# A decoder layer on eight cores: row scales applied by GpSimd from a copy by ScalarE, the last out-projection started three chunks early, the last probabilities and the last h shared with VectorE

## What was changed

The row-scale multiply goes from VectorE to GpSimd. GpSimd is given SBUF operands: ScalarE copies the spread scales and the unnormalised outputs together (up to 128x512 in place of 128x256), and the PSUM bank is free after that copy. The space for the copy is a part of cv, later of sx. `row_scales` runs in the slot itself, after its first cell. The last cross out-projection does its bias and three of its four chunks before slot 24 begins. In the last group-tile, the probabilities of heads 2 and 3 are subtracted by VectorE. For MLP tiles 0 and 1 the maximum of h is one reduction over all four quarters; for tile 3 VectorE rounds quarters 1 and 3. For the last tile the row maximum before quantisation is found from the maximum and the minimum of the rows before the layer norm. The tables that place projections, weight loads and MLP chunks, and the order of the calls in a slot on VectorE, GpSimd and ScalarE, are changed as well. The first load of x goes ahead of the bias load.

```diff
--- before.py
+++ after.py
@@ -40,31 +40,32 @@
 EARLY = 2
 CELLS = 2 * HG
 NS = SLOTS
-TAIL = LAG + NS + 2
+TAIL = LAG + NS + 1
+DVE_QUARTERS = (1, 3)
 
 PIECES = F * D // (P * 512)
 BATCH = 4
 LOADS = 3 * PIECES // BATCH
 
...
-
-W_ABS_AT = (-2, -1, 1, 1, 2, 3, 3, 4, 4, 5, 5, 6)
-W_ABS, W_SUM, W_QUANT = -2, 8, 10
+QKV_NORM = (-3, 1, 6, 8)
+
+W_ABS_AT = (-1, 0, 1, 2, 2, 3, 4, 4, 5, 5, 6, 6)
+W_ABS, W_SUM, W_QUANT = -1, 7, 10
 
...
 
-MLP_QUARTERS = (((16, True), (16, False), (16, False), (17, False)), ((18, False), (19, True), (19, False), (20, True)),
-                ((21, False), (22, False), (22, False), (23, False)), ((26, True), (27, True), (27, True), (28, True)))
+MLP_QUARTERS = (((16, True), (16, True), (16, False), (17, False)), ((19, True), (19, True), (19, True), (19, True)),
+                ((22, True), (22, False), (22, False), (23, True)), ((26, True), (26, False), (26, False), (27, False)))
 MLP_TURN = MLP_DOWN = (18, 21, 24, 28)
 
...
@@ -140,6 +141,16 @@
     return t == NT - 1
 
 
+def by_dve(m, j):
+
+    return m == NS - 1 and j in (2, 3)
+
+
+def whole(t):
+
+    return t < NT - 2
+
+
 def mlp_turn(s):
 
     return [t for t in range(NT) if MLP_TURN[t] == s]
...
@@ -152,15 +163,15 @@
 
 
 PROJECTIONS = (
-    (-3, 0, "self_qk", 0, 0), (-3, 0, "self_qk", 0, 1), (-3, 6, "cross_kT", 0),
-    (-3, 7, "self_v", 0), (-1, 0, "self_kT", 0), (-1, 1, "self_qT", 0),
-    (-1, 3, "self_qk", 1, 0), (0, 3, "self_qk", 1, 1), (1, 7, "self_kT", 1),
-    (1, 7, "self_qT", 1), (3, 5, "self_qk", 2, 0), (3, 6, "self_qk", 2, 1),
-    (3, 7, "self_v", 1), (6, 1, "cross_v", 0), (6, 3, "self_kT", 2),
-    (6, 3, "cross_v", 1), (6, 5, "self_qT", 2), (7, 1, "cross_kT", 1),
-    (7, 2, "self_qk", 3, 0), (7, 5, "cross_kT", 2), (7, 7, "self_qk", 3, 1),
-    (7, 7, "self_v", 3), (8, 1, "cross_kT", 3), (8, 4, "cross_v", 2),
-    (8, 6, "self_v", 2), (8, 7, "cross_v", 3), (9, 6, "self_kT", 3),
+    (-3, 0, "self_qk", 0, 0), (-3, 0, "self_qk", 0, 1), (-3, 4, "self_v", 0),
+    (-2, 2, "cross_kT", 0), (-2, 4, "self_qT", 0), (-2, 5, "self_kT", 0),
+    (0, 2, "self_qk", 1, 1), (0, 4, "self_qk", 1, 0), (1, 4, "self_v", 1),
+    (2, 2, "self_kT", 1), (2, 4, "self_qT", 1), (3, 5, "self_qk", 2, 0),
+    (4, 0, "cross_v", 1), (5, 4, "cross_v", 2), (6, 0, "self_qk", 2, 1),
+    (6, 3, "self_qk", 3, 0), (6, 4, "cross_kT", 1), (6, 4, "self_qk", 3, 1),
+    (7, 1, "cross_kT", 2), (7, 5, "self_kT", 2), (7, 7, "self_qT", 2),
+    (8, 0, "cross_v", 0), (8, 2, "cross_kT", 3), (8, 3, "self_v", 2),
+    (8, 4, "cross_v", 3), (8, 4, "self_v", 3), (9, 5, "self_kT", 3),
     (9, 6, "self_qT", 3),
 )
...
@@ -181,19 +192,19 @@
         u[2].append(("cross_qT", cross_q_tile(s)))
     t = cross_out_tile(s)
     if t is not None:
-        u[0 if t == NT - 1 else 5 if t == cross_tile(s) else 0].append(("cross_out", t))
+        u[1 if t == NT - 1 else 5 if t == cross_tile(s) else 2].append(("cross_out", t))
     if x1_tile(s) is not None:
-        u[1].append(("feed", "x1", x1_tile(s)))
+        u[0].append(("feed", "x1", x1_tile(s)))
     if self_tile(s) is not None:
         u[3].append(("self_out", self_tile(s)))
     if x2_tile(s) is not None:
-        u[5 if x2_tile(s) == NT - 1 else 3].append(("x2T", x2_tile(s)))
-    for early, cell in ((True, 3), (False, 5)):
+        u[7 if x2_tile(s) == NT - 1 else 3].append(("x2T", x2_tile(s)))
+    for early, cell in ((True, 2), (False, 6)):
         for t, n in mlp_chunk(s, early):
             u[cell] += [("gate", t, n), ("up", t, n)]
     for t in mlp_turn(s):
         for n in range(NF):
-            u[3 + n].append(("hT", t, n))
+            u[4 + n].append(("hT", t, n))
     for t in mlp_down(s):
         u[7].append(("down", t))
     for k, f in enumerate(feeds(s)):
...
 
+        def spread(s):
+
+            return cv[:, NT - 1, :, :].rearrange("p h d -> p (h d)") if s < LAG + 2 else sx[0][:, 0, :]
+
...
                             sp.dma_start(dst, src).then_inc(part_out[which][j], step(f"part_out{which}_{j}", (u, r), 16))
 
+                    pending = list(fs)
+                    load_feed(pending.pop(0))
                     sp.dma_start(ball, bias_rows).then_inc(bias_raw, 16)
-                    pending = list(fs)
                     sp.dma_start(gcol[:], gcol_in).then_inc(cols_in, 16)
                     sp.dma_start(ccol[:], ccol_in).then_inc(cols_in, 16)
-                    load_feed(pending.pop(0))
                     for c in range(NC):
                         sp.dma_start(wa[:, c, :], wa_in[c]).then_inc(wa_loaded[c], 16)
...
@@ -708,8 +729,8 @@
 
                     def bank_free(s):
 
-                        if on(s - 3) or on(s - LAG - 3):
-                            pe.wait_ge(norm, upto("norm", s - 1))
+                        if on(s - 4) or on(s - LAG - 4):
+                            pe.wait_ge(r_read, upto("r_read", s - 2))
 
                     def probs(s, which, j):
...
                         pe.wait_ge(turned_read, upto("turned_read", (which, m, HG - 1)))
-                        bank_free(s)
+                        bank_free(s + int(which == "self") + int(which == "cross"))
                         if m % NG == 0 and which == "self":
                             pe.wait_ge(shared_read, upto("shared_read", (("self_v", m // NG), 0)))
                         if m == 0 and which == "cross":
                             for t in range(NT):
...
                         for k, n in ((0, m), (1, c)):
                             if on(n):
                                 for j in range(HG):
-                                    mm = pe.matmul(out_ps[(s - 1) % 2][j * HD:(j + 1) * HD, (2 + k) * P:(3 + k) * P],
+                                    mm = pe.matmul(out_ps[s % 2][j * HD:(j + 1) * HD, (2 + k) * P:(3 + k) * P],
                                                    rr[:, k, j:j + 1].to_broadcast([P, HD]), ident[:], start=True, stop=True)
                         mm.then_inc(r_full, step("r_full", s))
 
...
@@ -837,6 +858,20 @@
                             mm = pe.matmul(shared_ps[C.bank[("down", t)]][:], hT[:, c, :], wdT[:, c, :], start=c == 0, stop=c == KF - 1)
                         return mm
 
+                    def out_projection(u, chunks):
+
+                        kind, ps = u[0], shared_ps[C.bank[u]]
+                        w, b, k, lag = (woT, D, 1, LAG) if kind == "cross_out" else (wproj, 0, 0, 0)
+                        if 0 in chunks:
+                            freed(pe, u)
+                            if u[1] == 0:
+                                pe.wait_ge(wo_in if k else wproj_in, 16)
+                            pe.matmul(ps[:], ones16[64:67, :], bias16[64:67, b:b + D], start=True, stop=False)
+                        for c in chunks:
+                            pe.wait_ge(norm, upto("norm", NG * u[1] + c + 2 + lag))
+                            mm = pe.matmul(ps[:], oT[:, k, (c + lag) % NG, :], w[:, c, :], start=False, stop=c == NC - 1)
+                        return mm
+
                     def unit(u, s, started):
                         kind = u[0]
...
+                            out_projection(("cross_out", NT - 1), range(NC - 1))
                         for n, ((which, j), cell) in enumerate(zip(items(s), cells(s))):
                             if turned(s, which) is not None:
                                 probs(s, which, j)
...
+                            if n == 0:
+                                row_scales(s)
                             started = halved(s, n)
                             if started is not None:
                                 projection(started, range(NC // 2))
...
-                                "p (k n) -> p k n", n=P), ACT.Copy).then_inc(r_read, step("r_read", s))
+                            if s == LAG + 2:
+                                act.wait_ge(shared_full, max(upto("shared_full", (k, 2)) for k in ("self_kT", "self_qT")))
+                            act.activation(spread(s).rearrange("p (a k n) -> p a k n", a=2, k=2)[:, :, first:last, :],
+                                           out_ps[s % 2].rearrange("p (a k n) -> p a k n", a=2, k=2)[:, :, first:last, :],
+                                           ACT.Copy).then_inc(r_read, step("r_read", s))
 
                     def exponentials(s, k):
 
                         c = s - LAG
                         if k == 0:
                             rest_exp(c - 1, 2)
+                        elif k == 1:
                             rest_exp(c - 1, 3)
+                            read_scales(s)
                         elif k == 2:
-                            cross_exp(c, 0)
                             top_sum(c - 1, 2)
                             top_sum(c - 1, 3)
+                            cross_exp(c, 0)
                         elif k == 3:
                             cross_exp(c, 1)
                         elif k == 4:
-                            top_sum(c, 0)
                             rest_exp(c, 0)
```

(170 more changed lines are left out.)

33 lines of the change are left out of this document (21 added, 12 removed).

## The program it belongs to

```python
# x, ctx: (8, 512, 512) f32; 16 heads of 32; MLP width 2048
def self_attention(h):                    # on layernorm(x)
    q, k, v = heads(h @ W_attn + b_attn)
    q, k = layernorm(q) * q_gamma + q_beta, layernorm(k) * k_gamma + k_beta      # per head
    return (softmax(causal(q @ k.T * 32 ** -0.5)) @ v) @ W_proj + b_proj

def cross_attention(h, ctx):              # on layernorm(x)
    Q, K, V = heads(h @ Wq.T + bq), heads(ctx @ Wk.T + bk), heads(ctx @ Wv.T + bv)
    scores = Q @ K.T / sqrt(32)
    top, where = top_k(scores, 32)        # per query and head
    return (softmax(top) @ V[where]) @ Wo.T + bo

def act_quant(x):                         # per row, 8 bits
    scale = 127 / clip(max(abs(x)), 1e-5)
    return clip(round(x * scale), -128, 127) / scale

def mlp(x):                               # weights rounded to -1, 0, 1 times their mean magnitude
    gate = silu(act_quant(x) @ ternary(w_gate).T)
    return act_quant(gate * (act_quant(x) @ ternary(w_up).T)) @ ternary(w_down).T

x = x + self_attention(layernorm(x))
x = x + cross_attention(layernorm(x), ctx)
x = x + mlp(x)
```

## Baseline

| | |
|---|---|
| time, median of 2 runs | 551.83 us (551.76 to 551.89) |
| the profiled execution's own time | 554.68 us |
| its span (core 6, the slowest of 8; 539.3 to 552.9) | 552.9 us |
| VectorE busy | 442.2 us (80%) |
| TensorE busy, granted clock of core 6 | 406.3 us (73%), 0.824 |
| ScalarE busy | 347.6 us (63%) |
| GpSimd busy | 232.8 us (42%) |
| VectorE busy in 180 to 210, 240 to 270, 480 to 510 us | 29.93, 30.00, 30.00 us |
| VectorE busy in 100 to 150 and in 510 to 530 us | 29.55 of 50, 5.00 of 20 us |

### Its profile

The page is one execution under the profiler, slowest core; times in us unless marked ns, Lnnn a source line. Parts: engine busy times, 40 slices in busy tenths (PEclk is TensorE's granted clock), DMA queues, the critical chain, the costliest instruction groups (busy, mean ns, idle before and its releaser), DMA issues. The chain is left out here.

```text
span 552.9 us, 8598 instructions; the slowest of 8 cores (539.3 to 552.9 us)
## 1 busy us (share of the span) xinstructions
PE 406.3 (73%) x2494; PEld 229.0 (41%) x2494; DVE 442.2 (80%) x977; ACT 347.6 (63%) x828; POOL 232.8 (42%) x306
## 2 busy tenths in 40 slices
PE   1985999948999776779786777569648571667875
PEld 1332534623345464454454544334444340434433
DVE  4634837464889998979999897999998999999261
ACT  1125526345668774999999499984638773667321
POOL 2154222101272235255464527282844646547612
PEclk9988589988999987665896777797879786597897
DMA  7997764222224041235222424200101100001010
GB/s 219 324 311 195 231 188 151 99 62 69 65 63 143 2 172 42 92 98 190 78 76 84 135 55 145 63 1 1 39 22 37 52 26 20 1 2 58 20 38 20
DMA packets 23246, 50.94 MB, mean 92 GB/s; under 512 B 5024, under 2 KB 13216, under 8 KB 19360
## 3 DMA queue, kind: packets, MB, share of 16 engines
q1 hardware_dynamic: 23200, 50.39, 29.9%
HBM read 38.82 MB, written 3.15 MB: 76 GB/s over the span
## 5 line engine op out<-in xcount | busy, mean ns | idle before, releaser
L1157 DVE MATCH_REPLACE8 wa<-top,wa 128x512 f32<-128x512 f32 x224 | 149.7, 676 | 0.0
L1150 DVE MAX8 top<-wa 128x8 f32<-128x512 f32 x224 | 143.0, 680 | 0.0
L1517 POOL TENSOR_TENSOR wa<-wa 128x512 f32<-128x512 f32 x56 | 70.5, 1276 | 83.7 <-ACT wa L1053 83.6
L1019 ACT ACTIVATE PT<-bank 128x512 f32<-128x512 f32 (+3 forms) x128 | 65.4, 522 | 21.3 <-PE bank L725 20.8
L797 PE MATMUL bank<-ck_stack,cq_stack 128*128 128x512 f32 x64 | 37.4, 584 | 31.2 <-DMA cq_stack<-part 25.5
L1047 ACT ACTIVATE wa<-wa,cnb 128x512 f32<-128x512 f32 x56 | 40.9, 730 | 26.5 <-POOL cnb L1524 26.4
L1304 DVE TENSOR_REDUCE snb<-sP 128x2 f32<-128x256 f32 (+3 forms) x32 | 25.8, 816 | 34.6 <-ACT sP L1032 34.6
L825 PE MATMUL bank<-wa,xT 128*128 128x512 f32 x96 | 50.4, 664 | 2.7 <-DVE wa L1335 2.7
L880 PE MATMUL bank<-mlp,late 128*128 128x512 fp8e4 x128 | 38.3, 454 | 17.6 <-DVE late L1267 12.1
L725 PE MATMUL bank<-ident,wa 128*128 128x128 f32 x224 | 43.2, 331 | 0.9 <-ACT PT L1019 0.9
L1053 ACT ACTIVATE wa<-wa,cnb 128x512 f32<-128x512 f32 x56 | 39.4, 734 | 6.3 <-DVE wa L1157 6.3
(11 more groups left out here) (144 smaller groups left out, 778.7 us busy)
## 6 DMA issues: line engine op xcount, KB each, us to landing
stage<-in_mlp SPq DMA_DIRECT2D x24, 1024.0 KB, 5.5
ck_stack<-part SPq DMA_DIRECT2D x64, 64.0 KB, 2.0
wa<-in_wa SPq DMA_DIRECT2D x4, 768.0 KB, 9.9
cq_stack<-part SPq DMA_DIRECT2D x64, 48.0 KB, 2.0
late<-x_rows SPq DMA_DIRECT2D x8, 256.0 KB, 2.8
late<-in_x SPq DMA_DIRECT2D x4, 256.0 KB, 10.7
mlp<-in_ctx_t SPq DMA_DIRECT2D x1, 1024.0 KB, 10.6
mlp<-in_wck SPq DMA_DIRECT2D x1, 1024.0 KB, 12.6
```

The lines of the kernel that those rows point to most:

```text
L1019: act.activation(PT[C.turned_into(label)][:, 0:n], turned_ps[C.bank_of(label)][:, 0:n], ACT.Copy).then_inc(turned_read, step("turned_read" ...
L1150: dve.max(top8[:, c % 2, j, r, :], src).then_inc(topk, step("topk", (c, r, "max", j)))
L1157: dve.match_replace(cW(c, j), top8[:, c % 2, j, r, :], src, REPLACED).then_inc(topk, step("topk", (c, r, "replace", j)))
L1517: pool.tensor_tensor(cS(m, j), cS(m, j), cW(m, j), ALU.subtract).then_inc(cprob, step("cprob", (m, j)))
```

## Expected

VectorE, almost gapless from about 114 to 508.75 us, bounds the search; in the 44 us tail each link is waited for. Gains 5.6 + 1 + 6 + 6 less 4.6 make 14 us: 538 us, range 528 to 547.

## On the chip

The kernel now needs 4.2% less time.

The changed kernel is faster: its time is 0.958 of the kernel before (95% interval 0.949 to 0.967). On the 551.83 us of before that is 528.6 us, 23 us less. Measured again beside the experiments, on another chip, the ratio was 0.952 (0.922 to 0.981). The ratio is taken from fast executions alone; in the slow ones, which both kernels have, the cores of one die or of both show a lower granted clock and take longer.

A forecast was written before the change was run, and what follows sets the result against it.

The forecast's parts named there:

- The waits of the head maxima: Search stretch: 19.7 us of waits for score copies; second half after four more search rounds, a third back, 6 us.
- The multiply taken off VectorE: Search stretch: the row-scale multiply leaves VectorE, some 17 of 23 instructions of 327 ns, about 5.6 us gained.
- One reduction over all of h for two tiles: Search stretch: one whole reduction in place of four for the first two MLP tiles, about 1 us gained.
- The tail: The 44 us after the search, where each link is waited for: its changes together were to gain 6 us.
- Three chunks of the last out-projection ahead: After the search: three of four chunks done early leave about 1.4 of 5.40 us on TensorE; 3 us gained.
- the shared probabilities: After the search: the last probabilities, 2.50 us on GpSimd, are shared, 1 us gained.
- The row maximum from the unnormalised rows: After the search: the row maximum no longer waits for the layer norm and ends about 1.3 us earlier.
- The shared rounding of the last h: After the search: the last quantisation, 2.71 us, is shared, but the down projection sets the pace; 0.7 us gained.
- 4.6 us given back: Loss of 4.6 us: ScalarE's wider copies, longer way from GpSimd's multiply to out-projections, later self exponentials of heads 2 and 3.
- The rival: Search: later maxima delay ScalarE, VectorE waits over 1 us in each of 16 slots, 566 us; slower by over 2% 0.06.

## Afterwards

### Why the gain was forecast and came out larger than the sum

The forecast was 538 us, range 528 to 547; the changed kernel takes 0.958 of before, 528.6 us, at the low end of that range. **The main cause is VectorE's time in the stretch of the top-32 searches: the multiply left VectorE, and the new order of the calls with the new tables took the waits for ScalarE's score copies off it.** On a core with a like granted clock in both traces (0.81 and 0.82) that stretch went from 388.8 to 371.7 us: 5.6 us of VectorE's busy time and 11.5 us of its idle time. The waits of the head maxima for score copies, 13.6 us on that core before, were gone. The start gave 1.7 us and the tail 0.2 us.

- **The multiply taken off VectorE, 5.6 us forecast: right, and shown.** The 16 multiplies in the search took 5.6 us on VectorE (nine of 406 ns and seven of 273). With the multiply alone put back on VectorE its busy time rose by 5.9 us on one core, the search stretch by 6.9 us and the core span by 5.6 us in the median of the cores. That run reads SBUF where the kernel before read PSUM, and its multiplies are somewhat slower, so it somewhat overstates what the multiply cost. GpSimd's version takes 729 ns against VectorE's 406 for 128x256, which cost the search nothing that can be seen: GpSimd was busy for 186 of its 389 us and had the room. The Trainium skill, page Perfetto Trace Analysis, section Optimizing Scalar/DVE Operations, warns that GpSimd and VectorE share an SBUF read port, so that offloading between those two might not help. Here it helped in full; the searches still took 677 ns a MATCH_REPLACE8, as before (676).
- **One reduction over all of h for two tiles, 1 us forecast: right by its rows, not measured apart.** Sixteen reductions of 677 ns became eight of 681 and two of 2286 (core 0), 10.7 to 10.0 us, and two of the four reductions of 157 ns that combine quarters went too, so 1.0 us over the whole span. With the multiply that is 6.6 us of instructions forecast; VectorE's busy time in the search fell by 5.6 us in all, since the rows of neighbouring instructions overlap.
- **The waits of the head maxima, a third of 19.7 us or 6 us forecast: mis-sized, 11.5 us of idle time went.** The mechanism was half of it. The waits of the maxima did vanish, from 19.7 to 1.4 us on the slowest cores and from 13.6 to nothing on core 0. But with that call alone put back, in the changed kernel, the search grew by 4.9 us, all idle. With it alone moved in the kernel before, the ratio was 0.997 (0.992 to 1.003): the waits fell to 4.0 us and idle time came up at other rows that wait for ScalarE. So the late maxima are worth about 5 us in the new order and with the new tables, and nothing measurable in the old ones. The two single undoings make 11.8 us (6.9 and 4.9) of the 17.1. About 5 us is left, nearly all of it idle time, which by exclusion goes to the tables and the order of the other calls taken together; which call or table entry earns it was not separated.
- **The tables were left out of the sum, and that was a missing step.** With the tables of before and everything else as changed the kernel took 571 us, ratio 1.020 (0.999 to 1.041): the first MAX8 came 17 us later in the median than in a kernel with the new tables on the same chip, and the search idled 22.1 us at a clock of 0.80, where the changed kernel idles 14.3. GpSimd waited 20.5 us for the parts of a projection that the old table places late, with the head norm behind it in its queue, which so started 6 us later. TensorE's granted clock ahead of the first MAX8 was lower as well, 0.78 to 0.80 against 0.86 to 0.94; the rest of the 17 us was not separated. This shows that new order and old tables clash; it does not show what the new tables would gain in the old order, which was not tried.
- **The tail, 6 us forecast: wrong, 0.2 us came.** From the end of the search to the end the core took 41.8 us before and 41.6 after, at a granted clock of 0.92 and 0.95; the cores with 0.96 in both took 41.4 and 41.5 us before and 41.7 after, so even the 0.2 us may be the clock's. Three chunks of the last out-projection ahead were to take 3 us out of the path. They stand in TensorE's queue in front of the last value matmuls, which start only 8.4 us after the search ends (core 0), and 5.4 us after it in the kernel before; with the early chunks taken out they start 6.5 us after it, and the tail is 41.75 us against 42.75 in the median of eight cores. Kernels with the same tail differ by 0.6 us in that median, so the chunks ahead cost something under 1 us and gave nothing. They also had little to give: in the kernel before, TensorE already ran the first chunks while the last multiply was under way.

  The other terms of the tail: from the end of the search to the last residual add it took 10.5 us before (498.51 to 508.99 us) and 11.9 after (479.70 to 491.59), so this part lost 1.4 us, with the shared probabilities in it, and they paid back nothing that shows. The row maximum from the unnormalised rows gave 1.0 us of the 1.3 forecast: from that add to the quantisation of the row 4.5 us in place of 5.5. The shared rounding of the last h gave 0.2 us of the 0.7 forecast, from its scale to the final add 8.7 us against 8.9; the first step behind the scale became slower, as the last section shows.
- **4.6 us given back through ScalarE, the longer way and the later exponentials: nothing of it shows.** ScalarE's copies grew from 7.5 to 11.2 us in total (23 of 326 ns, then 16 of 525 and 7 of 398, core 0) and its busy time in the search from 290.5 to 292.1 us, while VectorE's idle time in the search fell. With the multiply back on VectorE, the wide copies kept, idle time was much the same (13.3 us against 12.4), so the longer way through GpSimd costs nothing there. The 11.5 us of idle time are a net figure; a loss by the wide copies inside it is not excluded, as no run took these alone away.

From the 14 us forecast to the 19.0 of core 0: 5.8 less in the tail, 4.6 for the loss that did not come, 5.5 more idle time, 1.0 less busy time and 1.7 for the start, which was not counted. The first two nearly cancel, and that was luck.

The time is that of the slowest core, and there the two traces differ by 24.8 us (552.9 and 528.1): 18.6 in the search, of which 13.0 are idle time (27.3 us before and 14.3 after, both at a clock of 0.80), 5.0 ahead of it and 1.3 in the tail. So the start counts for more there than on core 0. In the kernel before, the cores with a granted clock of 0.87 to 0.90 ahead of the search begin it at 113.0 to 115.9 us, and those with 0.92 to 0.94 at 109.6 to 110.8. In the changed kernel that clock is 0.97 to 1.00 on all cores and the search begins at 105.9 to 109.4 us. No run shows which of the edits did that; the lower clock with the old tables put back points to the tables.

The rival, a later second half of the maxima that delays ScalarE and makes VectorE wait in each slot, was forecast to cost 16 us or more. In the old order the wait did change its place, and moving that call alone gained nothing and cost nothing; in the changed kernel it did not happen.

### What to carry to other kernels

Where one engine is near 95% busy in a stretch, split each difference there into its busy and its idle time at a like clock: the busy part can be forecast from mean durations, the idle part only from all queues together. A late call on the busiest engine removes its own wait, and the wait comes up elsewhere unless the producer's queue and the tables are fitted as well. Work done "ahead" helps only if nothing on the path stands behind it in the same queue: look at what comes next on that engine, not only at how long the moved work takes.

### What the runs showed of the hardware

A lower granted clock of TensorE goes with a longer time even where VectorE is the busiest engine. The changed kernel with the maxima of heads 2 and 3 put back ran on two chips: at a clock of 0.75 in the search the stretch took 385.96 us, at 0.80 377.95 us, with VectorE busy for 361.5 and 361.3 us. All 8 us are idle time of VectorE. On these two cores its waits for ScalarE's copies of scores, which TensorE computes, are 17.4 and 11.4 us in the two largest rows. These 8 us are more than either part of the change cost that was undone alone (6.9 and 4.9). Two chips were compared, so another difference between them is not excluded.

A small instruction of GpSimd beside one of VectorE can take more than twice its time. The changed kernel, core 0, the last h:

```profile
509.53 0.88 DVE L1316 TENSOR_SCALAR stage<-stage,hcol 128x512 f32<-128x512 f32 x2
509.58 0.49 POOL L1534 TENSOR_TENSOR hcol<-hcol,wscale 128x1 f32<-128x1 f32 x1 [12.23 <-DVE hcol L1312]
510.04 1.60 POOL L1539 TENSOR_SCALAR stage<-stage,hcol 128x512 f32<-128x512 f32 x2
```

The kernel before, core 0, the same place:

```profile
528.42 0.19 POOL L1476 TENSOR_TENSOR hcol<-hcol,wscale 128x1 f32<-128x1 f32 x1 [12.67 <-DVE hcol L1260]
528.58 2.69 POOL L1479 TENSOR_SCALAR stage<-stage,hcol 128x512 f32<-128x512 f32 x4
```

The 128x1 multiply took 0.49 us while VectorE's TENSOR_SCALAR (484 ns of one) ran, and 0.19 us alone; the two quarters that follow took 0.80 us each in the mean against 0.67. The moved multiply shows it too: the 128x128 form took 0.94 us beside VectorE's subtraction of the shared probabilities and 0.46 us beside the searches or with VectorE idle (core 0). It goes the other way as well: on core 0 VectorE's last step of the row maximum, 128x1, began at 495.02 while GpSimd's TENSOR_SCALAR of 0.76 us ran, took 0.55 us and ended with it at 495.57; a like step just before took 0.16. MAX8 and MATCH_REPLACE8 show none of this: the multiply beside them took 0.46 us as it did alone, and MATCH_REPLACE8 took 675 ns in both kernels on core 0. By the shared read port of the Trainium skill, page Perfetto Trace Analysis, section Optimizing Scalar/DVE Operations, this is what offloading between the two risks, and these rows agree; no run here took the overlap away by itself.
